# One PSUM bank for both keys' lookups in the rank loop, and Newton's step in one operation less

**Profiler page.** How to read it: one execution, slowest core, us unless ns; L and a number is a source line. 1 busy time by engine, 2 the same in 40 slices (tenths; PEclk the granted TensorE clock), 3 DMA queues, 4 the chain that set the end, 5 groups by cost and what they waited for, 6 DMA issues and landing times. The chain is left out here.

```text
span 2797.9 us, 48503 instructions
## 1 busy us (share of the span) xinstructions
PE 2513.6 (90%) x13966; PEld 2147.5 (77%) x13966; DVE 2019.2 (72%) x5260; ACT 1351.7 (48%) x2826; POOL 1743.3 (62%) x1890
## 2 busy tenths in 40 slices
PE   3666199997999969999999969999999699999998
PEld 3444088886888858999999958888888588888886
DVE  7888556664666646888788768888888566666666
ACT  1766045544666645555555433333333255555554
POOL 0777255554777765777777557777777455555554
PEclk9999999998999989999999989999999899999999
DMA  8998433334455553343333234433333245555553
GB/s 254 239 248 233 151 94 117 112 119 124 122 158 167 172 168 93 110 133 110 114 118 114 84 108 131 129 113 113 113 112 114 88 142 152 152 152 152 153 153 116
DMA packets 146934, 388.17 MB, mean 139 GB/s; under 512 B 34743, under 2 KB 35703, under 8 KB 146202
## 3 DMA queue, kind: packets, MB, share of 16 engines
q0 software_dynamic: 101408, 304.38, 36.4%
q1 hardware_dynamic: 44330, 80.12, 9.9%
q10 hardware_dynamic: 1056, 2.10, 0.2%
HBM read 261.74 MB, written 149.28 MB: 147 GB/s over the span
## 5 line engine op out<-in xcount | busy, mean ns | idle before, releaser
L1594 PE MATMUL c_pu<-c_Zhi,parts 128*128 128x256 f32 x640 | 181.6, 284 | 5.3 <-DVE c_Zlo L1519 5.3
L1596 PE MATMUL c_pu<-c_Zhi,parts 128*128 128x256 f32 x640 | 183.4, 287 | 0.0
L1595 PE MATMUL c_pu<-c_Zlo,parts 128*128 128x256 f32 x640 | 183.0, 286 | 0.0
L851 POOL DMA_INDIRECT f_Gsrc<-rows,indexS x80 | 77.3, 966 | 169.2 <-PE f_phsrc L2090 164.0
L2008 ACT ACTIVATE f_Mhi<-f_pm 128x512 fp32r<-128x512 f32 x80 | 47.9, 599 | 266.3 <-DVE f_pm L2041 263.1
L2032 DVE TENSOR_TENSOR f_Hlosrc<-f_phsrc,f_Hhisrc 128x512 fp32r<-128x512 f32 x80 | 55.3, 692 | 167.9 <-ACT f_Hhisrc L2002 167.9
L1756 ACT CAST d_Hhi<-d_ph 128x512 fp32r<-128x512 f32 x80 | 46.8, 585 | 229.7 <-PE d_ph L1870 229.6
L855 POOL DMA_INDIRECT h<-a_rows,indexD x80 | 80.1, 1001 | 123.6 <-ACT a_rows L1171 117.4
L1486 ACT ACTIVATE c_pu<-c_pu,c_b1col 128x256 f32<-128x256 f32 x160 | 61.9, 452 | 165.6 <-PE c_pu L1596 165.6
L831 PE MATMUL a_po<-parts,a_Thi 128*128 128x512 f32 x320 | 132.1, 413 | 0.3 <-DVE a_Tlo L1206 0.3
L831 PE MATMUL c_po<-parts,c_Uhi 128*128 128x512 f32 x320 | 129.6, 405 | 0.0
(11 more groups left out here) (472 smaller groups left out, 9635.7 us busy)
## 6 DMA issues: line engine op xcount, KB each, us to landing
rows<-r_xt SPq DMA_DIRECT2D x40, 520.0 KB
h<-q_zerorow SPq DMA_DIRECT2D x80, 256.0 KB
r_xt<-in_x SPq DMA_DIRECT2D x80, 256.0 KB, 4.9
selrowsD<-selD SPq DMA_DIRECT2D x1, 2640.0 KB, 9.1
selrowsS<-selS SPq DMA_DIRECT2D x1, 2640.0 KB, 14.6
q_keyrowD<-in_dst POOLq DMA_DIRECT2D x1, 2560.0 KB
q_keyrowS<-in_src POOLq DMA_DIRECT2D x1, 2560.0 KB, 30.6
o_wstage<-in_L_W ACTq DMA_DIRECT2D x2, 1024.0 KB, 5.6
```

The costliest lines, as they stand in the source:

```text
L851: return pool.indirect_dma_start(out, None, table, bass.IndirectOffsetOnAxis(ap=rows, axis=0))
L1594: pe.matmul(psum_u[:, o, :], g.Whi[2][:, c, cols], Zhi[:, c, :], start=c == 0, stop=False)
L1595: pe.matmul(psum_u[:, o, :], g.Whi[2][:, c, cols], Zlo[:, c, :], start=False, stop=False)
L1596: ins = pe.matmul(psum_u[:, o, :], g.Wlo[2][:, c, cols], Zhi[:, c, :], start=False, stop=c == C - 1)
```

**Old kernel.**

| what | value |
|---|---|
| time, median of 3 runs | 2798.58 us (2797.73 to 2798.6) |
| the profiled execution's own time | 2799.83 us |
| its span | 2797.9 us |
| rank loop in the trace | about 65 to 291 us |
| busy in the whole span | PE 90%, VectorE 72%, ScalarE 48%, GpSimd 62% |
| busy in 150 to 200 us | PE 33.0 of 50 us, VectorE 43.8, ScalarE 32.9, GpSimd 36.3 |
| DMA in 150 to 200 us | 0.92 of the 16 engines' time, 245 GB/s |

**Reference program.**

```python
edge_index = jnp.stack([src, dst])
h = jnp.maximum(_layernorm(x), 0.0)
x = x + _L0_gnn_ref(h, edge_index, W1, b1, W2, b2)   # msgs = h[src]; segment_sum(msgs, dst); two such layers
h = jnp.maximum(_layernorm(x), 0.0)
x = x + _L1_gnn_ref(h, edge_index, ...)              # agg = segment_sum(x[dst], src); two products; layer norm
...
def _layernorm(x, axis=-1, eps=1e-05):
    return (x - mean) / jnp.sqrt(var + eps)
```

**Patch.** In the rank loop the two keys' lookups of a tile get column ranges of one PSUM bank (before, each had a bank). One semaphore count tells that both keys' lookups are done. The two operations that added up the positions (128x1 each, one per key) become one of 128x2, which waits for both picks and for both keys' moves of eight tiles ago. In Newton's step the square's multiplication takes in the factor -0.5, and the addition of 1.5 moves into the last multiplication, so that five dependent operations become four, before the one for the biases.

```diff
-            posf = {k: f.ring("posf" + k, 2, [P, 1], F32) for k in KEYS}
-            posi = {k: f.ring("posi" + k, R, [P, 1], I32) for k in KEYS}
+            posf, posi = f.ring("posf", 2, [P, 2], F32), f.ring("posi", R, [P, 2], I32)
...
-            plook = {k: [f.ps(f"plook{k}{j}", [P, 512]) for j in range(2)] for k in KEYS}
+            plook = [f.ps(f"plook{j}", [P, 512]) for j in range(2)]
...
+                    wait(dve, q_look, T.t - 1)
                     for k in KEYS:
-                        wait(dve, q_look[k], T.t - 1)
                         dve.scalar_tensor_tensor(earlier[k][s][:, :], keyrow[k][:, bass.ds(T.t * P, P)],
...
-                    for k in KEYS:
-                        dve.wait_ge(q_look[k], T.t + 1)
-                        dve.scalar_tensor_tensor(picked[k][:, :], plook[k][s][:, 0:P], 1.0, OHlo[k][:, bass.ds(T.t, 1), :],
-                                                 ALU.mult, ALU.mult, accum_out=posf[k][s][:, :])\
-                            .then_inc(q_pick[k], 1)
+                    dve.wait_ge(q_look, T.t + 1)
+                    for m, k in enumerate(KEYS):
+                        dve.scalar_tensor_tensor(picked[k][:, :], plook[s][:, m * P:(m + 1) * P], 1.0,
+                                                 OHlo[k][:, bass.ds(T.t, 1), :], ALU.mult, ALU.mult,
+                                                 accum_out=posf[s][:, m:m + 1]).then_inc(q_pick[k], 1)
                     for k in KEYS:
                         dve.wait_ge(q_pick[k], T.t + 1)
                         wait(dve, q_moved[k][r], 16 * T.use(R))
-                        dve.scalar_tensor_tensor(posi[k][r][:, :], plook[k][s][:, P:P + 1], float(P), posf[k][s][:, :],
-                                                 ALU.add, ALU.add)\
-                            .then_inc(q_pos[k], 1)
+                    dve.scalar_tensor_tensor(posi[r][:, :], plook[s][:, 2 * P:2 * P + 2], float(P), posf[s][:, :],
+                                             ALU.add, ALU.add).then_inc(q_pos, 1)
...
-                    for k in KEYS:
-                        pool.wait_ge(q_pos[k], T.t + 1)
+                    pool.wait_ge(q_pos, T.t + 1)
+                    for m, k in enumerate(KEYS):
                         pool.wait_ge(q_ends[k], T.t + 1)
...
-                    for k in KEYS:
+                    wait(pe, q_pos, T.t - 1)
+                    for m, k in enumerate(KEYS):
                         pe.wait_ge(q_hot[k], T.t + 1)
-                        wait(pe, q_pos[k], T.t - 1)
-                        pe.matmul(plook[k][s][:, 0:P], OHhiT[k][s][:, :], table[k][s][:, :], start=True, stop=True)
+                        pe.matmul(plook[s][:, m * P:(m + 1) * P], OHhiT[k][s][:, :], table[k][s][:, :], start=True,
+                                  stop=True, skip_group_check=True)
                         pe.wait_ge(q_early[k], T.t + 1)
-                        pe.matmul(plook[k][s][:, P:P + 1], earlier[k][s][:, :], ones_b[:, 0:1],
-                                  start=True, stop=True, skip_group_check=True).then_inc(q_look[k], 1)
+                        ins = pe.matmul(plook[s][:, 2 * P + m:2 * P + m + 1], earlier[k][s][:, :], ones_b[:, 0:1],
+                                        start=True, stop=True, skip_group_check=True)
+                    ins.then_inc(q_look, 1)
...
-        n = number * 5
+        n = number * 4
...
         dve.wait_ge(self.s_step, n + 2)
-        dve.tensor_tensor(off, off, guess, ALU.mult).then_inc(self.s_step, 1)
+        dve.scalar_tensor_tensor(off, off, -0.5, guess, ALU.mult, ALU.mult).then_inc(self.s_step, 1)
         dve.wait_ge(self.s_step, n + 3)
-        dve.tensor_scalar(off, off, -0.5, 1.5, ALU.mult, ALU.add).then_inc(self.s_step, 1)
+        dve.scalar_tensor_tensor(scales, off, 1.5, guess, ALU.add, ALU.mult).then_inc(self.s_step, 1)
         dve.wait_ge(self.s_step, n + 4)
-        dve.tensor_tensor(scales, off, guess, ALU.mult).then_inc(self.s_step, 1)
-        dve.wait_ge(self.s_step, n + 5)
         dve.scalar_tensor_tensor(biases, mean, -1.0, scales, ALU.mult, ALU.mult).then_inc(self.s_bias, 1)
```

More of the change, by code:

```diff
@@ L306, in prepare_orders @@
             picked = {"D": iota_i[:, :].bitcast(F32), "S": f.sb("pickedS", [P, P], F32)}
-            posf = {k: f.ring("posf" + k, 2, [P, 1], F32) for k in KEYS}
-            posi = {k: f.ring("posi" + k, R, [P, 1], I32) for k in KEYS}
+            posf, posi = f.ring("posf", 2, [P, 2], F32), f.ring("posi", R, [P, 2], I32)
             cargo = {k: f.ring("cargo" + k, R, [P, 4], F32) for k in KEYS}
             pbase = {k: f.ps("pbase" + k, [P, 512]) for k in KEYS}
-            plook = {k: [f.ps(f"plook{k}{j}", [P, 512]) for j in range(2)] for k in KEYS}
-            q_tab, q_acc, q_square, q_hot, q_early, q_look, q_pick, q_pos, q_ends = (
+            plook = [f.ps(f"plook{j}", [P, 512]) for j in range(2)]
+            q_tab, q_acc, q_square, q_hot, q_early, q_pick, q_ends = (
                 {k: f.sem(n + k) for k in KEYS} for n in
-                ("q_tab", "q_acc", "q_square", "q_hot", "q_early", "q_look", "q_pick", "q_pos", "q_ends"))
+                ("q_tab", "q_acc", "q_square", "q_hot", "q_early", "q_pick", "q_ends"))
+            q_look, q_pos = f.sem("q_look"), f.sem("q_pos")
             q_moved = {k: f.sems("q_moved" + k, R) for k in KEYS}
@@ L415, in move @@
                     r = T.slot(R)
-                    for k in KEYS:
-                        pool.wait_ge(q_pos[k], T.t + 1)
+                    pool.wait_ge(q_pos, T.t + 1)
+                    for m, k in enumerate(KEYS):
                         pool.wait_ge(q_ends[k], T.t + 1)
                         pool.sem_inc(q_tick, 1)
-                        pool.indirect_dma_start(g.sorted[k], bass.IndirectOffsetOnAxis(ap=posi[k][r][:, 0:1], axis=0),
+                        pool.indirect_dma_start(g.sorted[k], bass.IndirectOffsetOnAxis(ap=posi[r][:, m:m + 1], axis=0),
                                                 cargo[k][r][:, :], None).then_inc(q_moved[k][r], 16)
@@ L444, in table_of @@
                         act.wait_ge(q_acc[k], T.t + 1)
-                        wait(act, q_look[k], T.t - 1)
+                        wait(act, q_look, T.t - 1)
                         nc.scalar.copy(table[k][s][:, :], pbase[k][0:NT, 0:P]).then_inc(q_tab[k], 1)
```

**Forecast.** VectorE was taken to set the rank loop's pace; 8.4 us off from Newton's step and a little more gave 2798.6 - 8.6 = 2790.0 us, range 2785.5 to 2796.

**Outcome.** The kernel needs nearly the same time, 0.20% more.

| what | before | after |
|---|---|---|
| time, median of 31 runs each | 2798.34 us | 2804.20 us |
| ratio to before (95% interval) | | 1.0020 (1.0015 to 1.0026) |
| the profiled execution's own time | 2799.83 us | 2802.76 us |
| its span | 2797.9 us | 2800.7 us |
| barrier behind the rank loop, in the trace | 291.0 us | 295.9 us |

The kernel became slower by 0.2%, 5.9 us. In the two traces the barrier behind the rank loop comes 4.9 us later, and the rest is 2.1 us shorter, so the loss lies in the rank loop. (The two traced executions lie 2.9 us apart, the medians 5.9 us.)

What follows compares the result with a forecast made beforehand.

Steps and rivals of the forecast that it cites:

- Newton's step: In the rank loop on VectorE: one dependent operation less saves 0.21 us, 40 times, 8.4 us, called 8.
- The merged position saves almost nothing: In the rank loop: the merged operation waits for S's pick read-out; saves at most 0.03 us a tile, 0 to 2.4 us.
- the strongest way to a loss: Four waits start the merged operation 0.1 us later, 8 us back, or DMA engines fill up: 2799 us; slower: chance 0.03.
- comes off the total: The rank loop ends in a barrier, so VectorE's saving there shortens the whole kernel; nothing behind it is changed.
- One bank and one count for both lookups: TensorE's lookups in the rank loop have over a microsecond of slack, so one count for both keys costs nothing.
- The cap by GpSimd: In the rank loop: 1.25 us per indirect DMA, 5.0 us per two tiles, stops the gain at 14 us off, 2784.
- The cap by the DMA engines: In the rank loop: DMA engines at 0.93 would go to about 0.97, a near limit to a larger gain.

**Why the prediction was wrong.**

Predicted were 2790.0 us, between 2785.5 and 2796, and faster; the kernel takes 2804.2 us and is slower.

- **The main cause: the one operation that now adds up both keys' positions starts 0.18 us later in nearly each tile than the second of the old two, since the wait that ends last stands ahead of other waits.** With the four waits in the order D's pick, D's move, S's pick, S's move, the operation carried D's pick, long done, and the wait for S's pick, which ends last, was the first of two wait instructions in a row. After it ended, 0.075 us passed to the second wait instruction and 0.10 us more to the operation. With nothing altered but the order, so that the operation carries the wait for S's pick, the kernel took 2789.5 us, 13 us less than the changed kernel by the ratios (0.9972 and 1.0020 to before).

- **The sum, redone.** From the start of S's read-out to the statistics it was 0.19 us before and 0.37 us after, 0.18 us more in 72 tiles; in the first eight tiles, without the waits for moves, 0.27 us, 0.08 more. That is 72 x 0.18 + 8 x 0.08 = 13.6 us lost. Newton's step gives back 40 x 0.20 = 8.0 us. Net 5.6 us slower; measured 5.9 us, and 4.9 us at the barrier behind the loop in the traces.

- **The step that failed** is "The merged position saves almost nothing", at most 0.03 us a tile. It took for granted that the merged operation starts when the old second one did, at 180.21 us, because the read-out of S's pick was over. For the data that is right: the result can be used 0.12 us after the read-out's start, as the old second operation did, and as the merged one did with only two waits in front of it (one semaphore for both picks, one for both moves; 2791.7 us). What was not costed is the way from the last semaphore to the operation. Before the change each operation had its pick's wait as its own, and the wait for the move was passed earlier, while the pick ran. The prediction did name this road as the strongest way to a loss, "four waits in a row", but gave it 0.1 us a tile and 8 us, no order of the waits, and to all ways to a loss together a chance of 0.03. It was 0.18 us and 13.6 us, and the four waits cost nothing in the right order.

- **Newton's step was sized rightly in the loop:** 0.21 us were forecast for each of 40 pairs of tiles, and the step was 0.20 us shorter. That VectorE's gain there "comes off the total" was only partly right. With the short step alone the barrier behind the loop came 9 us earlier and the kernel took 2795.0 us against 2796.6, 0.9996 (0.9986 to 1.0005), since the last layer ran 2% slower in most of its second half: in every fourth tile one VectorE operation started 0.10 us later, and VectorE's lead over TensorE was used up at tile 40. Why it started later stays open. With the merged operation and its waits in the good order the gain did reach the end: 2789.5 us, close to what was forecast.

- **One bank and one count for both lookups cost nothing in the loop,** as forecast. With the two position operations put back and the bank and the count kept, VectorE's operations lay as in the kernel before, and the barrier came at 283.7 us.

- **The cap by GpSimd was right, its size in part by luck.** With the statistics of x moved between the picks and the position, VectorE no longer waited there, GpSimd started an indirect DMA each 1.26 us without a break, and the kernel took 2783.5 us; 2784 was forecast for that limit. But only 11.3 us came from GpSimd's earlier end. The other 4.6 us of the barrier lie between GpSimd's last indirect DMA and the barrier, of which the forecast says nothing. The cap by the DMA engines did not show: their share went from 0.93 to 1.03 and the rate from 246 to 272 GB/s, and VectorE did not wait for x.

- **A rule that points the other way.** The Trainium skill, page "VectorE: DVE Perf Modes", section "Rules for kernel authors", advises for chained operations to minimize the number of operations and not that of semaphores. Here one operation less in a tile came with two wait instructions behind the last semaphore, and the kernel became slower: the measurement decides. The four waits in the good order, with the same number of operations, took 13 us less.

**What to carry to other kernels.**

Before merging two operations, write down the waits that the merged one inherits, and which of them ends last; put that one where the operation itself carries it (here: written first), and look in the trace's records for wait instructions between the last semaphore and the operation. Better still, issue an independent operation between producer and consumer: with the statistics there, all four waits were free and the loop's barrier came 20.7 us earlier (295.9 to 275.2 us; GpSimd's issues then set the pace). A gain in one stage has to be followed to the end of the kernel: a later stage whose engines run with a small lead can give it back.

**What the runs showed of the hardware.**

- VectorE can use the result of an accumulator read 0.12 us after the start of the read-out's record; an operation that does not wait for it starts together with that record (0.00 us, the statistics in all 80 tiles where they were moved ahead of the position). In the changed kernel the wait instruction in between that names one semaphore costs 0.075 us, and the one behind it that names two 0.10 us, both paid only after the semaphore that comes last. Whether the second costs more because it names two was not tested.
- Waits that are passed while an earlier operation runs cost nothing: one of 0.59 us lay under the picks.
- The last layer of this kernel stands at an edge. TensorE is busy throughout, but VectorE's lead shrinks from 3.0 us by some hundredths of a microsecond a tile. In two kernels that differed from the others only in the rank loop, the same VectorE operation of this layer started 0.10 us later in every fourth tile; they ran out of lead at tile 40 and took 7.13 us a tile, not 6.96, up to tile 70.
